# A new order of the engine programs in the first attention, with routing at lag two

## The diff under test

It reorders the step lists of all engines. The mask matmuls of all four score banks come ahead of the scores and open the accumulation. The transposes of the upper half of the probabilities (pt2, pt3) move to the next iteration. The routing of a tile runs one iteration earlier, except that its normalisation now stands at the end of the VectorE iteration before. Its rows are copied once more (r_kept), and the scatters read the copy. On GpSimd the scatters stand last in an iteration, and the loop has one iteration less at its end.

```diff
@@ -324,6 +324,7 @@
         self.xf = m.sb("r_xf", [P, D])
+        self.kept = m.sb("r_kept", [P, D])
         self.xfT = m.sb("r_xfT", [P, P])
@@ -340,7 +341,7 @@
         self.PE = Steps(m.sem("r_pe"), ["x", "logits", "rank"], 0)
-        self.SC = Steps(m.sem("r_act"), ["x", "logits"], 0)
+        self.SC = Steps(m.sem("r_act"), ["x", "logits", "kept"], 0)
         self.VE = Steps(m.sem("r_dve"), ["stats", "go", "aggr", "norm", "sc", "go_top", "top", "go_index", "index",
@@ -372,6 +373,9 @@
         act.activation(self.th[:, :], self.bank[:, P:P + E0], ACT.Tanh, scale=0.5).then_inc(self.SC.sem, 1)
+        if not (isinstance(it, int) and it == 0):
+            act.wait_ge(self.scattered, 16 * TOP0 * it)
+        act.activation(self.kept[:, :], self.xf[:, :], ACT.Copy).then_inc(self.SC.sem, 1)
 
@@ -391,10 +395,7 @@
             dve.wait_ge(self.PO.sem, self.PO.at("r2", it))
-            dve.wait_ge(self.PE.sem, self.PE.at("x", it - 1))
-
-            if not (isinstance(it, int) and it == 0):
-                dve.wait_ge(self.scattered, 16 * TOP0 * it)
+            dve.wait_ge(self.SC.sem, self.SC.at("kept", it - 1))
             dve.tensor_scalar(self.xf[:, :], xt, self.mv[:, 0:1], self.rstd[:, :], ALU.subtract,
@@ -423,6 +424,8 @@
             chain("position", dve.tensor_reduce(g["position"][:, it, :], self.at[:, :, :], AX_X, ALU.add))
+            if not (isinstance(it, int) and it == 0):
+                dve.wait_ge(self.scattered, 16 * TOP0 * it)
             dve.scalar_tensor_tensor(self.rows[:, :], g["chosen"][:, it, :], float(REGION),
@@ -436,9 +439,10 @@
             pool.wait_ge(self.VE.sem, self.VE.at("rows", it))
+            pool.wait_ge(self.SC.sem, self.SC.at("kept", it))
             pool.sem_inc(self.rows_seen, 1)
             for j in range(TOP0):
-                pool.indirect_dma_start(g["xs"], bass.IndirectOffsetOnAxis(self.rows[:, j:j + 1], 0), self.xf[:, :],
+                pool.indirect_dma_start(g["xs"], bass.IndirectOffsetOnAxis(self.rows[:, j:j + 1], 0), self.kept[:, :],
                                         None, bounds_check=E0 * REGION - 1).then_inc(self.scattered, 16)
@@ -477,15 +481,15 @@
 
-        PE = Steps(m.sem("a_pe"), ["s0", "s1", "pv0", "pv1", "v0", "y", "v1", "v2", "v3", "x",
-                                   "pt0", "pt1", "k0", "k1", "k2", "k3", "q0", "q1", "pt2", "pt3"])
-        SC = Steps(m.sem("a_act"), ["exp0", "exp1", "exp2", "pv0", "pv1", "exp3", "v0", "y", "v1", "v2", "v3", "x",
-                                    "pt0", "pt1", "k0", "k1", "k2", "k3", "q0", "q1", "pt2", "pt3"])
-        VE = Steps(m.sem("a_dve"), ["max0", "max1", "sub0", "max2", "sub1", "max3", "sub2", "sum0", "sub3",
-                                    "norm", "sum1", "recip0", "scale0", "scale1", "sum2", "sum3", "recip1", "scale2", "scale3",
-                                    "ystats", "go", "yaggr", "ynorm"])
+        PE = Steps(m.sem("a_pe"), ["m", "s0", "pt2", "s1", "pt3", "pv0", "pv1", "v0", "v1", "v2", "x", "v3", "y",
+                                   "k0", "k1", "k2", "k3", "q0", "q1", "pt0", "pt1"])
+        SC = Steps(m.sem("a_act"), ["pt2", "pt3", "exp0", "pv0", "exp1", "pv1", "v0", "exp2", "v1", "exp3", "v2", "x",
+                                    "v3", "y", "k0", "k1", "k2", "k3", "q0", "q1", "pt0", "pt1"])
+        VE = Steps(m.sem("a_dve"), ["max0", "max1", "sub0", "sub1", "max2", "max3", "sub2", "sub3", "norm",
+                                    "sum0", "sum1", "recip0", "scale0", "scale1", "sum2", "sum3", "recip1",
+                                    "ystats", "go", "yaggr", "scale2", "ynorm", "scale3"])
         PO = Steps(m.sem("a_pool"), ["y1", "y2", "g1", "g2", "x1"])
-        RING = PE.names[2:]
+        RING = [n for n in PE.names if n[0] not in "ms"]
         RSLOTS = 3
@@ -496,7 +500,10 @@
                 return True
-            tile = it + 1 if n[0] in "xkq" or n == "norm" else it - 1 if n[0] == "y" or n[:2] == "pv" else it
+            if n[0] in "xkq" or n == "norm":
+                tile = it + 1
+            else:
+                tile = it - 1 if n[0] == "y" or n[:2] == "pv" or n in ("pt2", "pt3") else it
             return 0 <= tile < TILES
@@ -507,7 +514,7 @@
                 body(it)
-            for it in range(TILES - 1, TILES + 3):
+            for it in range(TILES - 1, TILES + 2):
                 body(it)
@@ -518,28 +525,30 @@
                 def body(it):
+                    def masks(n):
+                        for q in range(4):
+                            pe.wait_ge(VE.sem, VE.at(f"sub{q}", it - 1))
+                            last = pe.matmul(
+                                scores[:, q, :].rearrange("p (k j) -> p k j", k=4)[:, :, 0:S],
+                                g["pick"][:, :], g["mask0"][:, it, :].unsqueeze(1).broadcast_to([P, 4, S]),
+                                start=True, stop=False, skip_group_check=True)
+                        return last
+
                     def score(n):
...
                         pe.wait_ge(SC.sem, SC.at(f"q{half}", it - 1))
-                        pe.wait_ge(VE.sem, VE.at(f"sub{2 * half + 1}", it - 1))
                         pe.sem_inc(pe_free, 1)
...
                                 r = slice(DH * a, DH * a + DH)
-                                pe.matmul(scores[S * b:S * b + S, 2 * half + a, k * P:k * P + P],
-                                          qT[r, c, S * b:S * b + S], kT[r, c, b, :], start=(k == 0), stop=False,
-                                          skip_group_check=True)
-                        for a in range(2):
-                            last = pe.matmul(
-                                scores[:, 2 * half + a, :].rearrange("p (k j) -> p k j", k=4)[:, :, 0:S],
-                                g["pick"][:, :], g["mask0"][:, it, :].unsqueeze(1).broadcast_to([P, 4, S]),
-                                start=False, stop=True, skip_group_check=True)
+                                last = pe.matmul(scores[S * b:S * b + S, 2 * half + a, k * P:k * P + P],
+                                                 qT[r, c, S * b:S * b + S], kT[r, c, b, :], start=False, stop=(k == 3),
+                                                 skip_group_check=True)
                         return last
...
                     def pv(n):
-                        if n == "pv0":
-                            pe.wait_ge(SC.sem, SC.at("pt3", it - 1))
+                        pe.wait_ge(SC.sem, SC.at("pt1", it - 1) if n == "pv0" else SC.at("pt3", it))
                         for k in range(4):
@@ -570,7 +579,7 @@
                         q = int(n[2])
-                        pe.wait_ge(VE.sem, VE.at(f"scale{q}", it))
+                        pe.wait_ge(VE.sem, VE.at(f"scale{q}", it if q < 2 else it - 1))
                         for k in range(4):
@@ -592,10 +601,10 @@
 
-                    emit = {"s": score, "v": proj_v, "y": out, "x": t_in, "k": proj_k, "q": proj_q}
+                    emit = {"m": masks, "s": score, "v": proj_v, "y": out, "x": t_in, "k": proj_k, "q": proj_q}
                     for n in PE.names:
-                        if n in ("s1", "pv1", "v3") and routes(it - 3):
-                            route.on_tensor(pe, it - 3, ("s1", "pv1", "v3").index(n))
+                        if n in ("v0", "y", "k3") and routes(it - 2):
+                            route.on_tensor(pe, it - 2, ("v0", "y", "k3").index(n))
                         if n in RING:
@@ -612,8 +621,8 @@
                     for n in SC.names:
-                        if n in ("exp0", "exp1") and routes(it - 3):
-                            route.on_scalar(act, it - 3, int(n[3]))
+                        if n in ("v0", "y") and routes(it - 2):
+                            route.on_scalar(act, it - 2, ("v0", "y").index(n))
                         if not runs(n, it):
@@ -623,7 +632,7 @@
                             continue
-                        act.wait_ge(PE.sem, PE.at(n, it))
+                        act.wait_ge(PE.sem, PE.at("v3" if n == "x" else n, it))
                         if n == "x":
@@ -661,11 +670,8 @@
                     for n in VE.names:
-                        if n in ("sum1", "sum2") and routes(it - 3):
-                            route.on_vector(dve, it - 3, 2 + ("sum1", "sum2").index(n))
                         if n == "ynorm" and routes(it - 2):
-                            dve.wait_ge(PO.sem, PO.at("x1", it - 1))
-                            route.on_vector(dve, it - 2, 0)
+                            route.on_vector(dve, it - 2, 2)
                         if not runs(n, it) or (n == "go" and not runs("y", it)):
@@ -685,7 +691,7 @@
                                 dve.wait_ge(VE.sem, VE.at(f"max{q}", it))
-                                dve.wait_ge(PE.sem, PE.at(f"pt{q}", it - 1))
+                                dve.wait_ge(PE.sem, PE.at(f"pt{q}", it - 1 if q < 2 else it))
```

(14 more changed lines are left out.)

## The program it belongs to

```python
q, k, v = (heads(q) * scale, heads(k), heads(v))
sim = jnp.einsum('bhid,bhjd->bhij', q, k)
...
sim = jnp.where(mask_full[:, None, None, :], sim, max_neg)
attn = jax.nn.softmax(sim.astype(jnp.float32), axis=-1).astype(sim.dtype)
out = jnp.einsum('bhij,bhjd->bhid', attn, v)
out = out.transpose(0, 2, 1, 3).reshape(b, m, INNER)
out = out @ Wout
return layernorm(out, ln_o_g, ln_o_b)
...
x = x + jnp.tanh(g_xattn[0]) * _L0_xattn_ref(ctx_1024, _layernorm(x, axis=-1), ...)
x = x + jnp.tanh(g_ffn[0]) * _L0_ffn_ref(_layernorm(x, axis=-1), ...)
# in _L0_ffn_ref: sel = sigmoid(xf @ expert_sel.T); sel_val, sel_idx = top_k(sel, 4)
```

## The kernel as it stood

| What | Value |
|---|---|
| time, median of 3 runs | 1837.86 us (1834.82 to 1838.15) |
| the profiled execution's own time, and its span | 1830.41 us, 1828.6 us |
| TensorE, VectorE, ScalarE, GpSimd busy, share of the span | 85%, 67%, 49%, 41% |
| the same in 150 to 400 us, of 250 us | 231.87, 188.78, 152.03, 86.34 us |
| granted TensorE clock, 150 to 400 us | 1.00 |
| two successive output projections of early tiles, without routing | start at 90.22 and 110.09 us, each after a TensorE wait of 1.66 us for the copy a_oT |
| 300 to 600 us: VectorE's a_y waits for GpSimd's a_rstd | 47.3 us in 15 waits |
| 300 to 600 us: GpSimd's scatters wait for VectorE's r_rows | 179.3 us in 15 waits |
| ScalarE's copy a_y_raw after the output projection | 420.33 us, 0.28 us long |
| VectorE, start to start: a_stats to a_mv, a_mv to the next, one scaling of a_probs | 0.44, 0.26, 0.60 us |
| VectorE, start of the selection (r_scores), in the iteration of the rows | 418.08 us |
| after the loop: last rank matmuls of the last full iteration; first matmul of the next stage | 732.76 us; 770.96 us |
| TensorE, eight transposes of probabilities | 402.37 us (next group at 403.79) and 409.10 us (next at 410.06) |

### Profiler output for the unedited kernel

One profiled execution on the slowest core, in us unless ns is written; L12 is line 12 of the kernel. 1 busy time (PEld: TensorE's weight loads), 2 busy tenths in 40 slices (PEclk: granted clock), 3 DMA queues, 4 the chain that ended last, 5 costly groups with the idle time before them and its releaser, 6 DMA issues. The chain is left out here.

```text
span 1828.6 us, 52403 instructions
## 1 busy us (share of the span) xinstructions
PE 1561.8 (85%) x16560; PEld 1209.4 (66%) x16561; DVE 1219.1 (67%) x3312; ACT 893.1 (49%) x1991; POOL 749.5 (41%) x1080
## 2 busy tenths in 40 slices
PE   0799999999999997239974999999987999999999
PEld 0577666777667765129973777777774667666676
DVE  4467777767777775327613777777774777777776
ACT  0466565665666564115642555656562333343333
POOL 5013333333333333432226777777632333333333
PEclk9999999999999998569996999999998999999999
DMA  9400000000000000166640000000000000000000
GB/s 244 112 1 17 13 11 11 13 16 11 11 11 14 14 11 12 34 200 185 192 144 24 23 22 20 22 23 23 17 13 3 4 6 4 4 6 4 6 4 6
DMA packets 75838, 69.28 MB, mean 38 GB/s; under 512 B 17506, under 2 KB 63954, under 8 KB 75666
## 3 DMA queue, kind: packets, MB, share of 16 engines
q1 hardware_dynamic: 57858, 32.34, 6.5%
q0 software_dynamic: 13824, 34.89, 6.1%
q10 hardware_dynamic: 4112, 1.48, 0.3%
HBM read 41.41 MB, written 27.26 MB: 38 GB/s over the span
## 5 line engine op out<-in xcount | busy, mean ns | idle before, releaser
L441 POOL DMA_INDIRECT expert_tokens<-r_xf,r_rows x128 | 138.6, 1083 | 409.5 <-DVE r_rows L426 359.4
L1587 ACT ACTIVATE d_th<-d_g_bank 128x512 f32<-128x512 f32 (+1 forms) x160 | 85.6, 535 | 240.1 <-PE d_u_bank L1526 107.9
L1736 POOL TENSOR_TENSOR d_h<-d_a,d_wts 128x512 f32<-128x512 f32 x128 | 134.4, 1050 | 101.2 <-DVE d_a L1628 47.3
L1400 POOL DMA_INDIRECT c_fetched<-expert_outputs,c_out_rows x128 | 134.5, 1051 | 60.9 <-issue 32.3
L1554 PE MATMUL d_y_bank<-wT,d_hT 128*128 128x128 f32 x1088 | 148.4, 278 | 0.0
L1554 PEld LDWEIGHTS d_y_bank<-wT,d_hT 128*128 128x128 f32 x1088 | 133.9, 192 | 12.7 <-issue 9.0
L1523 PE MATMUL d_g_bank<-wT,d_xfT 128*128 128x512 f32 x256 | 132.9, 601 | 1.8 <-ACTq L66 0.9
L1618 DVE SCALAR_TENSOR_TENSOR d_a<-d_th,d_g_bank 128x512 f32<-128x512 f32 (+1 forms) x160 | 96.9, 606 | 56.2 <-ACT d_th L1587 27.2
L556 PE MATMUL a_ring<-wkv,a_kvT 128*128 128x512 f32 x256 | 129.6, 622 | 3.0 <-PEq L66 2.7
L1526 PE MATMUL d_u_bank<-wT,d_xfT 128*128 128x512 f32 x256 | 131.6, 596 | 0.0
L584 PE MATMUL a_ring<-a_kvT,wkv 128*128 128x256 f32 x512 | 121.1, 391 | 3.2 <-ACTq L66 1.0
(11 more groups left out here) (234 smaller groups left out, 3886.8 us busy)
## 6 DMA issues: line engine op xcount, KB each, us to landing
b_rows<-expert_tokens SPq DMA_DIRECT2D x192, 64.0 KB, 2.0
expert_outputs<-b_y POOLq DMA_DIRECT2D x48, 256.0 KB, 2.9
b_values<-in_L_ffn_values_dram POOLq DMA_DIRECT2D x8, 512.0 KB, 8.8
ctx_sb<-in_ctx_dram SPq DMA_DIRECT2D x4, 512.0 KB, 7.7
x_sb<-in_x_dram SPq DMA_DIRECT2D x4, 512.0 KB, 7.5
expert_tokens<-r_xf,r_rows POOLq DMA_INDIRECT x128
c_fetched<-expert_outputs,c_out_rows POOLq DMA_INDIRECT x128
out_dram<-x_sb SPq DMA_DIRECT2D x32, 64.0 KB, 1.5
```

What stands on the lines that cost most here:

```text
L441: pool.indirect_dma_start(g["xs"], bass.IndirectOffsetOnAxis(self.rows[:, j:j + 1], 0), self.xf[:, :], None, bounds_check=E0 * REGION - 1) ...
L1400: pool.indirect_dma_start(fetched[:, j, :], None, g["ys"], bass.IndirectOffsetOnAxis(rows_u[:, j:j + 1], 0), bounds_check=SLOTS0 * P - 1). ...
L1587: ins = act.activation(th[:, q % 2, 0:WIDTH[q]], g_bank[:, q % 2, 0:WIDTH[q]], ACT.Tanh, scale=0.5)
L1736: pool.tensor_tensor(h[:, q % 2, :].rearrange("p (e i) -> p e i", e=8), a[:, q % 2, :].rearrange("p (e i) -> p e i", e=8), wts[:, 8 * q:8 ...
```

## Forecast, written ahead of the run

The prediction took TensorE to bound the changed stage. Gains of 9 us in the loop, 4 in the first tiles and 15 at the end sum to 28 us off 1837.9, so 1811 us, range 1796 to 1830.

## On the chip

The edit saved 2.7% of the run time.

The changed kernel took 1785.56 us (median of 4 runs, 1778.86 to 1787.23) against 1837.78 us for the kernel before (4 runs): a ratio of 0.973 with a 95% interval of 0.9701 to 0.9758, so it is faster by about 52 us. The forecast was 1811 us.

The account below looks back on a forecast made before the run.

Parts of the forecast that it names:

- TensorE bounds the stage: In the changed stage, TensorE sets the 20.61 us tile; removing its waits and stretched groups leaves about 18.4 us of work.
- two waits of 0.66 and 0.64 us: On TensorE per tile: 0.66 us for the attention output's copy before its projection, 0.64 us for the routing's normalised rows.
- a new wait of 1.8 us for r_sent: On TensorE ahead of the rank matmuls: a 6.3 us chain to r_sent, of which other work fills 4.5 us.
- a tile takes 20.2 to 20.5 us: In the steady loop: about 0.3 us less per tile, 9 us over 29 tiles.
- the terms I took away (0.64, 0.66 and 0.7 us): TensorE's two waits per tile, plus about 0.7 us of stretched groups: transposes of probabilities and one value projection.
- the first tiles give 4 us: At the stage's start, the tiles without routing lose waits of about 2 us, 4 us together.
- the end gives 15 us: In the tail, 732.8 to 771 us: one 13.6 us round falls away and part of another overlaps, 15 us.
- The other side: Rank wait and late evictions to the three-slot ring make a tile 21.5 us, kernel 1846 us; chance of slower 0.08.

## Afterwards

### Why the prediction was wrong

The main cause of the measured 52 us is that the change, by putting the scatters last on GpSimd, opened a closed round of VectorE and GpSimd. Before, the four indirect scatters (425.00 to 430.29 us) stood on GpSimd ahead of the rstd that VectorE needed for its next tile, and VectorE waited 3.15 us for it in every tile of 20.61 us. In the kernel before, with only the scatters put last on GpSimd, reading from a copy, and not one TensorE instruction moved, the tile fell to 19.96 us, the next stage started 31.0 us earlier and the kernel took 1807.5 us. The copy without that order changed nothing (ratio 0.9994). With the output projection two value projections later on TensorE as well it took 1788.7 us, and the next stage started 45.9 us earlier than before, of the 50.6 us of the whole change. The same move of the projection without the scatters' order left the tile as it was, so what the change's new order of TensorE brings to the loop it brings only once the round is open. The changed kernel with the scatters put first again, and the moved masks and transposes by themselves, were not run.

**That TensorE bounds the stage.** This step failed, and with it the place of the gain: the scatters' new order had no term in the forecast's loop. TensorE was the busiest engine (231.87 of 250 us), and I took its two waits of 0.66 and 0.64 us as the loss. Moving the projection away from its wait, in the kernel before, left the tile at 20.61 us, because the wait for the routing's normalised rows (r_xf) grew from 0.64 to 1.13 us; moving the routing's transpose too made it 20.79 us. The row that told it was in the table: between 300 and 600 us VectorE's a_y waited for GpSimd's a_rstd 47.3 us in 15 waits, and VectorE's whole list of waits had no TensorE in it. The Trainium skill, page "Perfetto Trace Analysis", section "Identifying Performance Opportunities", says that the matmuls' busy share is no good measure of how near TensorE is to its limit, that the share of its weight loads is one of two to take instead, and that the gaps of the busiest engine are to be traced to what ends them. The trace of the kernel before agrees: TensorE's weight loads were busy for 176.20 of 250 us, 70%, and VectorE for 188.78 us, 76%; so VectorE was the engine to take, and its largest gap was the one that counted. The kernel after bears the measure out less well. There the weight loads were busy for 218.77 of 300 us, 73%, and VectorE for 237.96 us, 79%, and yet TensorE's one wait of 1.61 us was worth 1.63 us a tile when it was taken away. So the shares alone did not name the engine that set the tile; the lists of waits did.

**That a new wait of 1.8 us for r_sent, the experts that each row goes to, appears ahead of the rank matmuls.** This was right in place, cause and nearly in size: 1.61 us. With the rank matmuls moved 2.7 us of work later the kernel took 1738.6 us, so this wait costs about 47 us of what the change could have given.

**That a tile takes 20.2 to 20.5 us, 9 us in all.** TensorE's work and the new wait do add up to the tile after, but both were mis-sized; this is the term that put the time outside the range. The tile took 19.74 us. TensorE's own work was 18.13 us where I had 18.4, and even that was a slip, as the terms I took away (0.64, 0.66 and 0.7 us) leave 18.6 of 20.61 us. Of the 1.18 us that left TensorE's groups between before (20.61 - 0.66 - 0.64 = 19.31) and after, by steps from start to start, 0.38 us are the routing's transpose and logits, 0.34 us the transposes of probabilities and 0.19 us the masks. The 0.46 us that I read as a stretch of two of those transposes was none that a wait of VectorE made: with the scatters alone put last they still took 1.41 us. The wait was 1.61 us where I had 1.8; and the upper half of my interval, up to 0.3 us a tile, stood on no row at all. Together the loop gave 23.5 us, not 9.

**That the first tiles give 4 us.** They gave 1.7 + 3.4 = 5.1 us.

**That the end gives 15 us, by the copy and one lag less.** It gave 22.0 us, measured from the 31st projection. Behind the last projection it gave 15.9 us (42.38 to 26.43), near the forecast; what the forecast missed by starting at 732.8 us is the last round of the loop, which fell from 22.0 to 16.0 us and to 16.7 us already with the scatters put last, since VectorE waited 5.76 us for a_rstd behind them there. The cause was half wrong: the copy alone left the two gaps ahead of the routing's transposes, 9.60 and 9.13 us, at 9.62 and 8.71 us, and the scatters' place on GpSimd took 12.6 us away with the routing still three iterations behind. The rest of the 22.0 us came with the shorter lag and the other moves of the change, which were not run apart. What remains of the landing is short: the last copy r_kept starts at 709.55 us, 1.29 us after the last of the scatters before it has ended on GpSimd (708.26 us), and the last rank matmuls start 1.83 us after the r_sent that they read is ready. The same page of the Trainium skill, section "DMA Instruction — SWDGE (GPSIMD)", says that the recorded end of such a transfer is the end of making its descriptors, not of moving the data; this wait agrees: the scatter was issued at 707.27 us, and the page of the profile has a median of 2.3 us from issue to landing.

**The other side.** The forecast way to a slower kernel, a tile of 21.5 us, did not occur: ScalarE's copies for the ring did not hold TensorE up, as TensorE's list of waits in the kernel after, 300 to 600 us, has the one for r_sent alone.

### What to carry to other kernels

Before a wait on the busiest engine is priced, look for a closed round elsewhere: if the list of waits of a second engine names only a third engine, and the third one's names only the second, those two can set the period, as they did here, and waits of the busiest engine then only move when they are taken away. In an engine program of an iteration, long transfers that nobody waits for soon belong behind the short results that others wait for; here that order, with the copy, was worth 32 us. Then place each reader behind as much other work as its producer's chain is long: 2.7 us of work between r_sent and its reader turned a wait of 1.61 us a tile into none.

### What was unexpected in the hardware

TensorE ran for a whole stretch without a recorded wait: with the rank matmuls moved later in the changed kernel it was busy for 300.00 of 300 us (300 to 600 us), where the kernels before and after have 278.33 and 275.96 us, all at a granted clock of 1.00. The same matmuls took less recorded time in another order, 18.13 us a tile against 19.31 us of apparent work before. With the scatters alone put last, TensorE's own order untouched, it was 19.96 - 0.95 = 19.01 us, so 0.30 us of the difference went with the waits of other engines. The other 0.88 us came only with TensorE's new order, and whether that was waiting inside groups or the cost of their sequence is not shown. And each of the four scatters held GpSimd for about 1.0 to 1.4 us with 0.3 us between them, 5.3 us in all, although they move only 128 rows each.
